# Routing in the queries' room, weights loaded in the routing and in the first four slots

### Which function is being tuned?

```python
# x (8, 4096, 1024); per sequence:
h = layernorm(x)
q, k, v = elu(h Wq + bq) + 1, elu(h Wk + bk) + 1, h Wv + bv     # 16 heads of 64
x1 = x + (q (k^T v) / (q sum(k))) @ w_proj + b_proj              # linear attention
h2 = layernorm(x1)
scores = (h2 @ router_w.T + router_b) / max(temperature, 0.1)
gates = sinkhorn(scores, 3 rounds: minus logsumexp over experts, then over tokens); rows normalized
top 2 of 8 experts per token, their gates divided by their sum
out = x1 + h2 + sum over the 2: gate * ((relu(h2 @ wg[e]) * (h2 @ wp[e])) @ wo[e])   # FF = 2048
```

### What does the change do?

The routing's big arrays move to the room of the queries, so the routing doesn't share memory with the h2 stores and the gates' store. The one-hots are built with the tokens' index innermost from a loaded 2 MB constant; the Sinkhorn round takes its row exponentials by a division and its column sum by one matmul. The biases are loaded on ScalarE's queue, each with a semaphore of its own. Two pieces of the first stream are loaded in the second stage, four when its last x1 is made; the six of the second stream in slots 0 to 3. The expert weights are six tensors, so one index serves all pieces. The down matmul follows the third chunk of the next slot instead of the first, goes through its weights by halves, and the transposes follow two chunks behind, with three th buffers.

```diff
-    b = np.zeros((128, 232), np.float32)
-    b[:, 0:NX] = np.arange(NX)
-    b[:, 72:200] = np.arange(128)
-    b[:, 200:232] = 1 + np.arange(32)
+    chunk = np.broadcast_to(1 + np.arange(64) % 32, (128, 64))
+    count = np.broadcast_to(np.repeat(np.arange(128), 64), (128, 8192))
...
-    wall_d = nc.dram_tensor("w_experts", [E * NP * 128, PIECE], F32, kind="ExternalInput").ap()
+    wall_d = [nc.dram_tensor(f"w_experts{q}", [E * 128, PIECE], F32, kind="ExternalInput").ap() for q in range(NP)]
...
-    rou = Region(R0, TOP)
-    onehX = rou("onehX", [128, 64 * 2 * NX], BF16)
+    rou = Region(A0, TOP)
+    cn = rou("cn", [128, 128 * 64], BF16)
+    onehL = rou("onehL", [128, 128 * 64], BF16)
+    onehX = rou("onehX", [128, 2 * NX * 64], BF16)
     exC = rou("exC", [128, NX * 7])
     exU, exE, exB, exP, tkR, tkF, tkM = (rou(n, [128, NX]) for n in ("exU", "exE", "exB", "exP", "tkR", "tkF", "tkM"))
     tab = rou("tab", [128, 2 * NX])
-    onehL = man("onehL", [128, 64 * 128], BF16, WRK + 8192)
-    skr = Region(WRK + 8192, WRK + 24576)
-    wsel, skE, sk2, sel1, sel2, vslot, tslot = (
-        skr(n, [128, 256]) for n in ("wsel", "skE", "sk2", "sel1", "sel2", "vslot", "tslot"))
+    wsel, skE, sk2, sel1, sel2, vslot = (rou(n, [128, 256]) for n in ("wsel", "skE", "sk2", "sel1", "sel2", "vslot"))
...
-        sy.dma_start(out=bk1[:], in_=bqkv_d[DM:2 * DM].unsqueeze(0).broadcast_to([128, DM])).then_inc(s_bias, 16)
-        sy.dma_start(out=bv[:], in_=bqkv_d[2 * DM:3 * DM].unsqueeze(0).broadcast_to([128, DM])).then_inc(s_bias, 16)
-        sy.dma_start(out=bq[:], in_=bqkv_d[0:DM].rearrange("(c p) -> p c", p=128),
-                     allow_slow_non_contiguous=True).then_inc(s_bias, 16)
-        sy.dma_start(out=bprojB[:], in_=bproj_d.unsqueeze(0).broadcast_to([128, DM])).then_inc(s_bias, 16)
...
+        sy.wait_ge(s_at, 3 * NSUB)
+        sy.dma_start(out=cn[:], in_=cn_d).then_inc(s_cn, 16)
...
-        early = [0, 1, 2, 3, 5]
+                         in_=wall_t[q][(E - 1) * st]).then_inc(s_wi[st][q], 16)
+
+        gp.wait_ge(s_bp, 16)
+        early = [0, 1]
...
-            if i >= 8 and i % 4 == 0 and early:
+            if i >= 20 and i % 4 == 0 and early:
...
             if follower(x):
-                gp.wait_ge(s_gp, 4 * x + 1)
-                gather_weights(x, 0)
+                for q in range(3):
+                    gp.wait_ge(s_gp, 4 * x + q + 1)
+                    gather_weights(x, q)
...
-            if follower(x):
-                for q in range(1, 3):
-                    gp.wait_ge(s_gp, 4 * x + q + 1)
-                    gather_weights(x, q)
...
-        first_piece(0, 4)
+        for q in (2, 3, 4, 5):
+            first_piece(0, q)
...
-        for q in range(4):
-            first_piece(1, q)
...
-        for q in range(4, NP):
-            first_piece(1, q)
...
+            if x < 2:
+                first_piece(1, 2 * x)
+                first_piece(1, 2 * x + 1)
+            elif x < 4:
+                first_piece(1, 2 + x)
...
-            mm = t.matmul(psTab[:], onehL[:, 128 * ci:128 * (ci + 1)], onehX[:, 2 * NX * ci:2 * NX * (ci + 1)],
-                          start=(ci == 0), stop=(ci == 63))
+            mm = t.matmul(psTab[:], onehL[:].rearrange("p (w c) -> p w c", c=64)[:, :, ci],
+                          onehX[:].rearrange("p (w c) -> p w c", c=64)[:, :, ci], start=(ci == 0), stop=(ci == 63))
...
-            for dmh in range(2):
-                if x >= 1:
-                    t.wait_ge(s_y, 2 * (x - 1) + dmh + 1)
-                for r in range(16):
-                    if dmh == 0 and r % 4 == 0:
-                        t.wait_ge(s_tT, 4 * x + r // 4 + 1)
-                    if dmh == 0 and r % 8 == 0:
-                        have_piece(x, 4 + r // 8)
-                    mm = t.matmul(p3o[dmh][:], tT[:, 128 * r:128 * (r + 1)],
-                                  wts[st][:, 4 * PIECE + DM * r + 512 * dmh:4 * PIECE + DM * r + 512 * (dmh + 1)],
-                                  start=(r == 0), stop=(r == 15))
-                mm.then_inc(s_o, 1)
+            if x >= 1:
+                t.wait_ge(s_y, 2 * x)
+            for half in range(2):
+                have_piece(x, 4 + half)
+                for dmh in range(2):
+                    for r in range(8 * half, 8 * half + 8):
+                        if dmh == 0 and r % 4 == 0:
+                            t.wait_ge(s_tT, 4 * x + r // 4 + 1)
+                        mm = t.matmul(p3o[dmh][:], tT[:, 128 * r:128 * (r + 1)],
+                                      wts[st][:, 4 * PIECE + DM * r + 512 * dmh:4 * PIECE + DM * r + 512 * (dmh + 1)],
+                                      start=(r == 0), stop=(r == 15))
+                    if half == 1:
+                        mm.then_inc(s_o, 1)
 
         transpose_tokens(0)
         for x in range(NX):
-            gate_and_up(x, 0)
-            if x >= 1:
-                transpose_t(4 * x - 1)
-                down(x - 1)
-            for c in range(1, 4):
+            for c in range(4):
                 gate_and_up(x, c)
-                transpose_t(4 * x + c - 1)
-                if c == 2 and x + 1 < NX:
-                    transpose_tokens(x + 1)
+                if 4 * x + c >= 2:
+                    transpose_t(4 * x + c - 2)
+                if c == 2:
+                    if x >= 1:
+                        down(x - 1)
+                    if x + 1 < NX:
+                        transpose_tokens(x + 1)
+        transpose_t(4 * NX - 2)
         transpose_t(4 * NX - 1)
         down(NX - 1)
...
-        v.wait_ge(s_hst[0], 8 * NSUB)
-        v.wait_ge(s_hst[1], 8 * NSUB)
...
-            v.wait_ge(s_sks, 4 * it + 1)
-            v.reduce_sum(sk32b[:], r3(sk2), axis=AX.X).then_inc(s_skv, 1)
-            v.wait_ge(s_sks, 4 * it + 2)
-            v.tensor_tensor(r3(sk2), r3(skE), over_e(sk32c), ALU.subtract).then_inc(s_skv, 1)
-            v.wait_ge(s_sks, 4 * it + 3)
+            v.wait_ge(s_sks, 3 * it + 1)
+            op = v.reduce_sum(sk32b[:], r3(sk2), axis=AX.X)
+            op.then_inc(s_skv, 1)
+            v.wait_ge(s_skv, 4 * it + 2)
+            own(v.reciprocal(sk32c[:], sk32b[:]))
+            own(v.tensor_tensor(r3(wsel), r3(sk2), over_e(sk32c), ALU.mult))
             v.reduce_sum(sk8[:], wsel[:].rearrange("p (s e) -> p e s", e=8), axis=AX.X).then_inc(s_skv, 1)
-            v.wait_ge(s_skt, 2 * it + 1)
-            v.tensor_copy(skL8[:], psk1[:]).then_inc(s_skv, 1)
-            v.wait_ge(s_sks, 4 * it + 4)
-            v.tensor_tensor(skdg[:], eye8[:], skL8b[:, 0:1].broadcast_to([8, 8]), ALU.mult).then_inc(s_skv, 1)
-            v.wait_ge(s_skt, 2 * it + 2)
-            v.tensor_copy(sk8[:], psk2[:]).then_inc(s_skc, 1)
-            v.wait_ge(s_skc, it + 1)
-            v.tensor_tensor(r3(scores), r3(sk2), sk8[:].unsqueeze(1).broadcast_to([128, 32, 8]),
+            v.wait_ge(s_sks, 3 * it + 2)
+            own(v.tensor_tensor(r3(sk2), r3(skE), over_e(sk32l), ALU.subtract))
+            v.wait_ge(s_sks, 3 * it + 3)
+            v.tensor_tensor(r3(scores), r3(sk2), sk8L[:].unsqueeze(1).broadcast_to([128, 32, 8]),
                             ALU.subtract).then_inc(s_skv, 1)
-            v.wait_ge(s_skv, 7 * (it + 1))
-        v.wait_ge(s_sks, 13)
+            v.wait_ge(s_skv, 4 * (it + 1))
...
-        v.wait_ge(s_gst, 16)
-        ohX = onehX[:].rearrange("p (c w) -> p c w", w=2 * NX)
-        v.tensor_tensor(onehL[:].rearrange("p (c w) -> p c w", w=128), loB[:].unsqueeze(2).broadcast_to([128, 64, 128]),
-                        cb[:, 72:200].unsqueeze(1).broadcast_to([128, 64, 128]), ALU.is_equal)
-        own(v.tensor_tensor(ohX[:, :, 0:NX], xB[:].unsqueeze(2).broadcast_to([128, 64, NX]),
-                            cb[:, 0:NX].unsqueeze(1).broadcast_to([128, 64, NX]), ALU.is_equal))
-        own(v.tensor_scalar(ohX[:, :, NX:2 * NX], ohX[:, :, 0:NX], cf[:, 0:1], None, ALU.mult))
-        v.tensor_tensor(ohX[:, 0:32, 0:NX], ohX[:, 0:32, 0:NX],
-                        cb[:, 200:232].unsqueeze(2).broadcast_to([128, 32, NX]), ALU.mult)
-        v.tensor_tensor(ohX[:, 32:64, 0:NX], ohX[:, 32:64, 0:NX],
-                        cb[:, 200:232].unsqueeze(2).broadcast_to([128, 32, NX]), ALU.mult).then_inc(s_one, 1)
+        v.wait_ge(s_cn, 16)
+        cn3 = cn[:].rearrange("p (w c) -> p w c", c=64)
+        ohX = onehX[:].rearrange("p (v w c) -> p v w c", v=2, c=64)
+        own(v.tensor_tensor(ohX[:, 0], cn3[:, 0:NX], xB[:].unsqueeze(1).broadcast_to([128, NX, 64]), ALU.is_equal))
+        own(v.tensor_scalar(ohX[:, 1], ohX[:, 0], cf[:, 0:1], None, ALU.mult))
+        v.tensor_tensor(ohX[:, 0], ohX[:, 0], cb[:].unsqueeze(1).broadcast_to([128, NX, 64]), ALU.mult)
+        v.tensor_tensor(onehL[:].rearrange("p (w c) -> p w c", c=64), cn3, loB[:].unsqueeze(1).broadcast_to([128, 128, 64]),
+                        ALU.is_equal).then_inc(s_one, 1)
...
+        s.dma_start(out=bk1[:], in_=bqkv_d[DM:2 * DM].unsqueeze(0).broadcast_to([128, DM])).then_inc(s_bk, 16)
```

(168 more changed lines are left out.)

### Where does the old version spend its time?

The page is one execution under the profiler, slowest core; times in us unless marked ns, Lnnn a source line. Parts: engine busy times, 40 slices in busy tenths (PEclk is TensorE's granted clock), DMA queues, the critical chain, the costliest instruction groups (busy, mean ns, idle before and its releaser), DMA issues.

```text
span 2447.7 us, 35399 instructions; the slowest of 8 cores (2390.1 to 2447.7 us)
## 1 busy us (share of the span) xinstructions
PE 2160.6 (88%) x12483; PEld 1057.0 (43%) x12483; DVE 785.2 (32%) x1415; ACT 656.0 (27%) x1126; POOL 752.6 (31%) x681
## 2 busy tenths in 40 slices
PE   3999998877507999989979997997999897999998
PEld 1444444444303444434434443443444443444443
DVE  3656655666452222212212221221222121222221
ACT  1454453766500121111112111211112121111211
POOL 0000001233202444434434442442444343444432
PEclk9999999988758999999989998998999998999999
DMA  9311110899674122682862268278239359222221
GB/s 189 76 44 49 54 37 35 227 231 242 179 122 92 34 40 40 129 138 37 144 123 40 36 106 157 40 127 144 36 56 190 56 90 175 42 33 37 40 35 27
DMA packets 108652, 228.25 MB, mean 93 GB/s; under 512 B 67578, under 2 KB 67834, under 8 KB 102338
## 3 DMA queue, kind: packets, MB, share of 16 engines
q0 software_dynamic: 83744, 165.18, 39.6%
q1 hardware_dynamic: 24738, 60.79, 7.7%
HBM read 1857.72 MB, written 62.52 MB: 785 GB/s over the span
## 4 chain that ended last, share of the span: by engine, by line
PE 72%; DMA 17%; DVE 3%; ACT 3%; issue 2%; another core or an unknown queue 1%; SPq 1%; POOL 0%; DVEq 0%; ACTq 0%; POOLq 0%
PE p3o L654 19%; PE p3g L629 17%; PE p3p L631 17%; DMA wts<-w_experts,idxW 11%; PE p1kv L476 7%; PE p1q L501 5%; DMA h_rows<-acH 4%; PE p2pr L547 3%; PE p3t L641 2%; PE p3h L610 1%; DMA xt<-x 1%; DMA gates<-wsel 1%; ACT aT_bf L1033 1%; ACT acH L1049 1%
## 5 line engine op out<-in xcount | busy, mean ns | idle before, releaser
L629 PE MATMUL p3g<-wts,hgT 128*128 128x512 bf16 x2272 | 863.8, 380 | 10.7 <-DMA wts<-w_experts,idxW 8.7
L631 PE MATMUL p3p<-wts,hgT 128*128 128x512 bf16 x2272 | 863.6, 380 | 0.0
L654 PE MATMUL p3o<-wts,tT 128*128 128x512 bf16 x2272 | 524.3, 390 | 78.4 <-DMA wts<-w_experts,idxW 78.4
L1079 ACT ACTIVATE rt<-p3g 128x512 f32<-128x512 f32 x284 | 169.5, 597 | 1441.6 <-PE p3p L631 1441.6
L390 POOL DMA_INDIRECT wts<-w_experts,idxW x414 | 413.2, 998 | 324.2 <-PE p3p L631 234.2
L952 DVE TENSOR_TENSOR th<-rt,p3p 128x512 bf16<-128x512 f32 x284 | 195.4, 688 | 891.2 <-ACT rt L1079 891.2
L654 PEld LDWEIGHTS p3o<-wts,tT 128*128 128x128 bf16 x2272 | 223.4, 100 | 348.8 <-issue 109.9
L629 PEld LDWEIGHTS p3g<-wts,hgT 128*128 128x128 bf16 x2272 | 222.9, 98 | 256.3 <-issue 14.6
L631 PEld LDWEIGHTS p3p<-wts,hgT 128*128 128x128 bf16 x2272 | 222.8, 98 | 244.4 <-issue 2.7
L398 POOL DMA_INDIRECT out<-ysb,idxS x71 | 115.0, 1620 | 654.0 <-issue 493.8
L966 DVE TENSOR_SCALAR ysb<-p3o,gt 128x512 f32<-128x512 f32 x142 | 106.7, 751 | 450.2 <-PE p3o L654 395.1
(11 more groups left out here) (171 smaller groups left out, 1238.6 us busy)
## 6 DMA issues: line engine op xcount, KB each, us to landing
xt<-x SPq DMA_DIRECT2D x64, 512.0 KB, 5.4
wts<-w_experts POOLq DMA_DIRECT2D x12, 2048.0 KB, 19.2
out<-base SPq DMA_DIRECT2D x32, 512.0 KB, 4.6
h_rows<-acH SPq DMA_DIRECT2D x32, 256.0 KB, 4.9
wts<-w_experts,idxW POOLq DMA_INDIRECT x414, 2.1
wqkv_sb<-w_qkv POOLq DMA_DIRECT2D x3, 2048.0 KB, 40.1
wproj_sb<-w_proj POOLq DMA_DIRECT2D x1, 2048.0 KB, 50.7
hg<-h_rows,idxT POOLq DMA_INDIRECT x71, 4.0
```

What stands on the lines that cost most here:

```text
L629: t.matmul(p3g[c % 2][:], hgT[x % 2][:, 128 * k:128 * (k + 1)], wts[st][:, PIECE * c + 512 * k:PIECE * c + 512 * (k + 1)], start=(k == 0), ...
L631: mm = t.matmul(p3p[c % 2][:], hgT[x % 2][:, 128 * k:128 * (k + 1)], wts[st][:, PIECE * c + 4096 + 512 * k:PIECE * c + 4096 + 512 * (k + 1 ...
L654: mm = t.matmul(p3o[dmh][:], tT[:, 128 * r:128 * (r + 1)], wts[st][:, 4 * PIECE + DM * r + 512 * dmh:4 * PIECE + DM * r + 512 * (dmh + 1)] ...
L1079: s.activation(rt[:], p3g[n % 2][:], AF.Relu).then_inc(s_rl, 1)
```

### What were the times without the change?

| what | before |
|---|---|
| time, median of 3 (lowest to highest) | 2451.85 us (2451.7 to 2627.28) |
| profiled execution: its time; span of the slowest core (all cores) | 2449.34 us; 2447.7 us (2390.1 to 2447.7) |
| TensorE busy; VectorE; ScalarE; GpSimd | 2160.6 us (88%); 785.2; 656.0; 752.6 |
| stretch 411 to 663 us: TensorE busy, granted clock, DMA share | 187.96 us, 0.87, 0.81 |
| stretch 663 to 752 us: the same | 9.16 us, 0.54, 0.61 |
| stretch 752 to 2447.7 us: the same | 1595.64 us, 0.97, 0.47 |
| down matmul to down matmul in the chain of waits, no stall between | 22.06 us |
| h_rows stores in the chain that ended last | 3.8% of the span |

### Faster or slower?

Change in run time: -2.6%.

The changed kernel takes 2391.84 and 2386.26 us; the ratio to the kernel before is 0.9744, with a 95% interval of 0.9695 to 0.9793. That is some 63 us off where 106 were forecast.

What follows compares the result with a forecast made beforehand. It took TensorE's order of work and the expert weights' loads to bound the kernel, so only waits could shrink: 71 us before the first slot, less 10 in first slots, plus 45 at switches, 106 off, giving 2345 us, range 2288 to 2398.

Steps and rivals of the forecast that it cites:

- Expert switches: Down product at a switch, waiting 78 us in 12 waits: coming two chunks later while six pieces load takes about 45 us back.
- First slots: Slots 0 and 1: second stream's pieces take about 34 us against a slot's 22; about 10 us lost.
- Attention's second half: Row stores behind early weight pieces: two pieces instead of five remain, at 8 us a piece, 24 us off.
- Routing: Before the first slot: VectorE's waits of 9.9 and 15.4 us go, shorter Sinkhorn rounds give some 5 us.
- case for the other side: Four pieces delay stores, constant and gathers; early stalls reach 40 us; 2510 us. Slower by over 2%: chance 0.04.
- One-hots: In routing, the 8.7 us one-hot and companions, 20 us in sum, read packed operands: 9 us off.
- The 8 us for the biases: At the start, the first evacuation waits for four bias loads; the change gives perhaps 8 us.

### Why was the prediction right in direction and too large?

The main cause of the measured gain is the new order of the slots: the down product behind the third chunk of the next slot instead of the first, with the weight gathers moved to fit. With the old order alone put back the kernel took 2424 to 2428 us, against 2386 to 2392 for the change and about 2450 before, and the stalls from slot 6 on, a mean over the cores of 45.1 us with the change, were 84.4.

- **Expert switches: right.** The prediction took 45 us back, because the down product comes later while the six pieces of a new expert load in the same unbroken time. Stalls from slot 6 on fell from 90.8 to 45.1 us, and the load of a switch took 77.2 us before and 76.9 after, so the mechanism held. That the sum fits so well is in part luck: 39.3 of the 45.7 us lie in slots that lose over 2 us, as at a switch; the rest are short pauses of single cores, which come and go between kernels with the same slots. With the down product going through its weights by output halves again, at its new place, slots that lose over 2 us summed to 46.1 us against 43.1, so that part of the change gave little.
- **First slots: the sum right, its terms not.** It expected 10 us lost: two stalls of 12, since the second stream's pieces, two behind each of slots 0 and 1, take longer than a slot, less one of 15.6 before. Measured 9.7 us. But the 15.6 was a transfer's time in the chain, for which TensorE waited 5.5 us (mean of the cores), and the two waits after are 8.7 and 5.3 us. Both terms were too large, and that they cancelled was luck.
- **Attention's second half: right, smaller.** Three pieces fewer were to save 24 us and saved 16.7; put back, they cost 17.3. A piece is thus worth 5.7 us to the chain, where 8 were assumed.
- **Routing: the step that failed.** The prediction counted both waits of VectorE, 9.9 us for the row stores and 15.4 us for the gates' store, and shorter Sinkhorn rounds as gone, 30 us in all. They are gone, and a round takes 5.3 us instead of 6.8, but the stage got only 16.4 us shorter: the constant which the new one-hots need was issued behind four weight pieces, landed 50.9 us later, and VectorE waited 13.2 us for it. Issued ahead of them it landed in 11.6 us, the stage was 29.0 us shorter than before, and the first slot began 14.5 us earlier than with the change as it is. The prediction had this only in its case for the other side. It also held that the four pieces, which it put at 68 us in one place and at 76 in another, bound the routing. They took 63 us on core 1, and with the constant early the last of them landed 15 us before the first token gather was issued, so they did not.
- **One-hots: the term with the wrong sign.** It took 9 us off for operands that VectorE reads packed. VectorE did save 9 us (20.0 to 10.9), but the layout that is packed for it makes TensorE read every 64th element: its 64 matmuls went from 5.8 to 17.9 us. With the old layout they took 5.9 us again. Net 2.7 us slower.
- **Start and tail: missed.** The 8 us for the biases did not come: TensorE waits for the attention weights, 46.28 us in the chain, and the second of their three loads lands at 47.8 us (mean of the cores) where it landed at 43.4. And the tail behind the last product, for which the prediction had nothing, grew by 5.6 us, where with the old order it grew by 1.4. On core 1 the last down product waits 2.8 us for a gather that is issued only behind the rows of the down product before it, and then takes 10.0 us at a granted clock of 0.70, where the one before it took 6.9 at 1.00.

Three misses explain most of the gap of 46 us in the mean span: 13.6 us of routing, 11.7 of the one-hots and their matmuls, 8.8 at the start; attention's 7.3 and the tail's 5.6 make up the rest, less 1.4 by which the other stages did better.

### What carries over to other kernels?

A load that is moved out of one stage's way lands in another's: ask which small transfer is issued behind it, and who waits for that. Moving the first stream's loads here saved 17 us in attention and cost 13 at a constant that could have gone first. When a layout is turned for one engine, cost the engine that reads it next. And where transfers run without a break, as the 77 us of a switch do here, a consumer that is moved later takes the shift off the stall: 39 us over some six switches, with the load as long as before.

### What did the runs show of the hardware?

Weights and moving columns read from SBUF at a step of 128 bytes cost TensorE 280 ns for 142 columns at a granted clock of 0.50, where packed ones took 119 ns at 0.50 and 64 at 1.00, and during the strided ones the clock never rose. A 2 MB load on SyncE's queue took 11.6 us when it was issued ahead of four 4 MB weight loads on GpSimd's queue and 50.9 us when issued behind them, although the two queues are separate. Beside that, some cores lose 0.4 to 0.95 us in most slots of an execution, where TensorE waits for ScalarE, up to 52 us on one core; they were neighbours (0 and 1, or 6 and 7) and not the same in every kernel, and why is open. So the time of the slowest core, the metric, can move by 16 us (2399.82 and 2416.05 us for one kernel) while the mean span moves by 5 (2377.7 and 2373.1).
